# Lo operand tiles of a gated graph network begin 64 bytes past a 2 KB boundary

### Which function is being tuned?

```python
h = relu(layernorm(x))                       # x: (16, 512, 256)
for _ in range(3):
    a = einsum('nm,bmd->bnd', adj, h)
    av = concatenate([a, a], -1)
    z = sigmoid(av @ w3.T + w3_b + h @ u3.T + u3_b)
    r = sigmoid(av @ w4.T + w4_b + h @ u3.T + u3_b)
    hv = tanh(av @ w5.T + w5_b + (r * h) @ u5.T + u5_b)
    h = (1 - z) * h + z * hv
return x + h
```

### Which lines change?

Sixteen floats of space, `past_boundary`, are put behind `cand`, and the lo tiles that are streamed (`adjT_lo`, `hf_lo`, `a_lo`, `rh_lo`) are allocated behind it. They then begin 64 bytes past a 2 KB boundary. All other operand tiles, the streamed hi tiles and the weights `hn_hi`, `hn_lo`, `wT_hi` and `wT_lo` among them, still begin on one. No instruction is added, removed or reordered.

```diff
--- before.py
+++ after.py
@@ -37,7 +37,7 @@
         minus_ident = sb("minus_ident", [P, P])
         to_boundary = sb("to_boundary", [P, 224])
         adj_rows = sb("adj_rows", [P, M, N])
-        adjT_hi, adjT_lo = sb("adjT_hi", [P, M, N], F32R), sb("adjT_lo", [P, M, N], F32R)
+        adjT_hi = sb("adjT_hi", [P, M, N], F32R)
         w_rows = {n: sb(f"{n}_rows", [P, C, 2 * D]) for n in ("w4", "w3", "w5")}
         w_rows |= {n: sb(f"{n}_rows", [P, C, D]) for n in ("u3", "u5")}
         wT_hi = {n: sb(f"{n}T_hi", [P, C, D], F32R) for n in w_rows}
@@ -49,20 +49,24 @@
         hn_lo = [sb(f"hn_lo{s}", [P, M, D], F32R) for s in range(SETS)]
         hf = [sb(f"hf{s}", [P, C, N]) for s in range(SETS)]
         hf_hi = [sb(f"hf_hi{s}", [P, C, N], F32R) for s in range(SETS)]
-        hf_lo = [sb(f"hf_lo{s}", [P, C, N], F32R) for s in range(SETS)]
         h_blocks = sb("h_blocks", [P, 4, M, C, 32])
         h_nodes = sb("h_nodes", [P, 4, M, C, 32])
         f_blocks = sb("f_blocks", [P, 4, C, M, 32])
         f_feats = sb("f_feats", [P, 4, C, M, 32])
         h_last = [sb(f"h_last{s}", [P, C, N]) for s in range(SETS)]
-        a_hi, a_lo = sb("a_hi", [P, C, N], F32R), sb("a_lo", [P, C, N], F32R)
+        a_hi = sb("a_hi", [P, C, N], F32R)
         u_kept = sb("u_kept", [P, C, N])
         r_buf = sb("r_buf", [P, C, N])
         z_buf = sb("z_buf", [P, C, N])
         rh = sb("rh", [P, C, N])
-        rh_hi, rh_lo = sb("rh_hi", [P, C, N], F32R), sb("rh_lo", [P, C, N], F32R)
+        rh_hi = sb("rh_hi", [P, C, N], F32R)
         keep = sb("keep", [P, C, N])
         cand = sb("cand", [P, C, N])
+        past_boundary = sb("past_boundary", [P, 16])
+        adjT_lo = sb("adjT_lo", [P, M, N], F32R)
+        hf_lo = [sb(f"hf_lo{s}", [P, C, N], F32R) for s in range(SETS)]
+        a_lo = sb("a_lo", [P, C, N], F32R)
+        rh_lo = sb("rh_lo", [P, C, N], F32R)
         bias_cols = sb("bias_cols", [P, 5, C])
         gate_bias = sb("gate_bias", [P, 3, C])
         stats = sb("stats", [P, M, 6])
```

### What did one profiled run look like?

The page is one execution under the profiler, slowest core; times in us unless marked ns, Lnnn a source line. Parts: engine busy times, 40 slices in busy tenths (PEclk is TensorE's granted clock), DMA queues, the critical chain, the costliest instruction groups (busy, mean ns, idle before and its releaser), DMA issues.

```text
span 931.6 us, 12030 instructions
## 1 busy us (share of the span) xinstructions
PE 926.9 (100%) x4139; PEld 769.9 (83%) x4139; DVE 704.4 (76%) x1245; ACT 493.0 (53%) x814; POOL 24.2 (3%) x29
## 2 busy tenths in 40 slices
PE   9999999999999999999999999999999999999998
PEld 8888888888888888888888888888888888888887
DVE  7778877678777787778877688766887579875765
ACT  5655455555654455555554455555554555555543
POOL 3000000000000000000000000000000000000000
PEclk9999999999999999999999999999999999999999
DMA  6221332213322233232232313323233222332112
GB/s 233 84 91 52 124 142 91 90 68 133 115 90 100 78 115 113 90 113 89 91 135 80 122 72 105 130 76 112 90 113 128 75 90 90 125 123 67 46 46 91
DMA packets 55519, 93.55 MB, mean 100 GB/s; under 512 B 7248, under 2 KB 40528, under 8 KB 55376
## 3 DMA queue, kind: packets, MB, share of 16 engines
q1 hardware_dynamic: 55504, 93.35, 28.0%
HBM read 44.05 MB, written 40.89 MB: 91 GB/s over the span
## 4 chain that ended last, share of the span: by engine, by line
PE 100%; POOL 0%; DVE 0%; issue 0%; POOLq 0%
PE bank L370 98%; PE bank L468 1%; PE bank L554 1%; PE bank L427 0%; PE bank L440 0%; PE bank L383 0%; PE bank L392 0%; PE bank L414 0%; PE bank L406 0%; PE bank L401 0%; DVE x_out L832 0%; POOL ident L333 0%; POOL ident L330 0%; POOLq L333 0%; POOL minus_half L331 0%
## 5 line engine op out<-in xcount | busy, mean ns | idle before, releaser
L896 DVE TENSOR_TENSOR rh<-r_buf,hf 128x512 f32<-128x512 f32 x96 | 65.6, 691 | 131.7 <-ACT r_buf L652 131.7
L370 PE MATMUL bank<-adjT_hi,hn_hi 128*128 128x512 f32 x376 | 146.3, 389 | 0.0
L370 PE MATMUL bank<-adjT_lo,hn_hi 128*128 128x512 f32 x376 | 146.3, 389 | 0.0
L370 PE MATMUL bank<-adjT_hi,hn_lo 128*128 128x512 f32 x376 | 146.3, 389 | 0.0
L676 ACT ACTIVATE cand<-bank,gate_bias 128x512 f32<-128x512 f32 x94 | 64.9, 690 | 97.8 <-PE bank L370 97.8
L576 ACT ACTIVATE a_hi<-bank 128x512 fp32r<-128x512 f32 x96 | 56.7, 592 | 110.9 <-PE bank L370 108.7
L652 ACT ACTIVATE r_buf<-bank,gate_bias 128x512 f32<-128x512 f32 x96 | 66.2, 690 | 68.7 <-PE bank L370 68.7
L711 DVE TENSOR_TENSOR a_lo<-bank,a_hi 128x512 fp32r<-128x512 f32 x96 | 65.5, 683 | 43.9 <-ACT a_hi L576 43.9
L576 ACT ACTIVATE u_kept<-bank 128x512 f32<-128x512 f32 x96 | 57.4, 598 | 73.2 <-PE bank L370 73.2
L839 DVE TENSOR_TENSOR cand<-z_buf,cand 128x512 f32<-128x512 f32 x94 | 62.9, 670 | 26.8 <-ACT cand L676 26.7
L370 PEld LDWEIGHTS bank<-adjT_lo,hn_hi 128*128 128x128 f32 x376 | 70.6, 188 | 14.7
(11 more groups left out here) (115 smaller groups left out, 1869.9 us busy)
## 6 DMA issues: line engine op xcount, KB each, us to landing
h_bounce<-h_blocks SPq DMA_DIRECT2D x47, 512.0 KB, 2.6
h_nodes<-h_bounce SPq DMA_DIRECT2D x188, 128.0 KB, 2.8
x_in<-in_x SPq DMA_DIRECT2D x16, 512.0 KB, 4.4
x_out<-x_in SPq DMA_DIRECT2D x16, 512.0 KB, 2.8
f_bounce<-f_blocks SPq DMA_DIRECT2D x15, 512.0 KB, 2.6
f_feats<-f_bounce SPq DMA_DIRECT2D x60, 128.0 KB, 2.8
out<-x_out SPq DMA_DIRECT2D x14, 512.0 KB, 2.7
w_rows<-in_L_gnn_w_w SPq DMA_DIRECT2D x3, 512.0 KB, 8.1
```

The costliest lines, as they stand in the source:

```text
L370: last = pe.matmul(dst[:, :], w, m, start=start and i == 0, stop=stop and i == len(passes) - 1, skip_group_check=onto)
L896: dve.tensor_tensor(rh[:, c, :], r_buf[:, c, :], hf[s][:, c, :], ALU.mult).then_inc(rh_ready, 1)
```

### How long did it take before?

| What | Before |
|---|---|
| median of 3 runs | 933.35 us (933.3 to 933.58) |
| profiled execution, its own time | 933.35 us |
| span of its trace | 931.6 us |
| TensorE busy (PE) | 926.9 us, 4139 matmuls |
| weight loads (PEld) | 769.9 us |
| VectorE (DVE) | 704.4 us |
| ScalarE (ACT) | 493.0 us |
| granted TensorE clock, mean of the core | 1.0 |

### What was expected?

The prediction took TensorE to bound the kernel everywhere, through the distance between passes. It summed no terms: the likeliest case was no change at 933.3 us, with 17.8 us possible either way; range 915 to 946 us.

### Did it help?

The kernel now needs 2.3% more time.

The kernel with the change takes 954.72 us (median of 4 runs, 954.63 to 954.81) against 933.38 us before: 1.0228 times as long, with a 95% interval of 1.0213 to 1.0243. The profiled execution took 954.63 us, its span is 952.8 us.

The account below looks back on a forecast made before the run.

Parts of the forecast that it names:

- TensorE bounds the kernel, and only the distance of two passes can move its end: Whole span: TensorE's only wait is 1.5 us at the start; nothing on it waits for VectorE, which writes the moved tiles.
- The 13.3 ns that a pass takes beyond 512 cycles: Every TensorE pass: 226.7 ns, about 544 cycles for 512 columns; the extra 32 cycles alone could change, but looked fixed.
- the forecast of no change: Whole kernel: likeliest single case, 933.3 us, with chance 0.36 of staying within 0.2%.
- The rival on the slower side: Lo passes: a 2 KB stream crossing a boundary may restart midway, 13.3 ns each, adding 17.8 us; slower had chance 0.28.
- The bounds: 1,336 lo passes, one in three: at most 13.3 ns each, 17.8 us either way; range 915 to 946 us.
- The rival on the faster side: Lo passes: the shift clears an address clash, saving 13.3 ns each, 17.8 us, giving 915.5 us; faster had chance 0.36.

### Why was the prediction wrong?

The changed kernel takes 954.72 us against 933.38 us. The cause is that the lo streams lie 64 bytes off, within 512 bytes, against the other tiles that TensorE reads in the same and in neighbouring passes; each of the 4,008 passes of 512 columns then takes 232.0 instead of 226.7 ns on average, which is 21.4 us. The runs show this by moving nothing but tiles: with all operand tiles 64 bytes off together the kernel took 933.49 us, and with the lo streams 512 bytes off 933.50 us.

- **TensorE bounds the kernel, and only the distance of two passes can move its end.** Right. After, TensorE still waits 1.5 us in all, the granted clock is 1.0, and the growth of the mean distance gives the whole difference. That VectorE writes the moved tiles plays no part: its busy time is 705.5 us after 704.4 us.
- **The 13.3 ns that a pass takes beyond 512 cycles look fixed, since weights at different 512-byte offsets meet the streamed tile with no change of the distance.** This is the step that failed, and with it the forecast of no change at 933.3 us. The observation holds (weights at 512-byte steps cost nothing before), but it is blind for anything that repeats every 512 bytes, and the shift was 64. With the lo streams at 512 bytes the distance stayed 226.7 ns, at 64 bytes it became 232.0 and at 128 bytes 233.3. So the part beyond 512 cycles is not fixed: it grew from 13.3 to 18.7 ns. The prediction did say that no row shows a shift of 64 bytes; it gave slower the smallest chance, 0.28, all the same.
- **The rival on the slower side: a 2 KB stream that crosses a boundary restarts in its middle and pays 13.3 ns again, 951.2 us.** It came within 3.5 us of the time, but by luck, since the runs rule its mechanism out. Lo streams at 512 bytes cross the same boundary and cost nothing (933.50 us), and streams that all cross it, with their weights at the same 64 bytes, cost nothing either (933.49 us). With all streams, hi and lo, 64 bytes off against the weights the kernel took 942.18 us, less than with a third of them off.
- **The bounds: at most 13.3 ns for each of 1,336 lo passes, range 915 to 946 us.** Too small, and wrongly placed, and the range ended below the 951.2 us of the prediction's own rival. The loss comes to 21.34 us / 1,336 = 16.0 ns for each lo pass, and the trace shows it spread over all passes: the distance after a pass rose from 226.7 to 231.4 and 232.5 ns where a hi tile is streamed and to 232.2 ns where a lo tile is. With the weights alone moved by 64 bytes, no lo stream stood out, and every pass took 233.3 ns (959.94 us).
- **The rival on the faster side: a clash of addresses that the shift clears.** The sign was the other way: of the placements that were timed, those with a multiple of 512 bytes between all operand tiles, as in the kernel before, are the fastest.

The distance to the weights counts even where all streams begin alike: all streams 64 bytes past the weights' places cost 8.7 us, the weights 64 bytes past the streams' 26.4 us. If the passes paid it one by one, the lo streams of the changed kernel, a third of all, would pay 8.7 / 3 = 2.9 us (an estimate). All weights lie on the boundary there, so that this sum holds whichever load a lo stream meets. With lo streams and lo weights moved together, which keeps the distance within each pair that starts together and changes only from pass to pass, the loss was 17.7 us. So most of the 21.3 us hangs on the change of place between successive passes and, by this estimate, is more than a sum of what single pairs cost. Whether there the streams hinder each other, or a stream and the load of a neighbouring pass do so with an effect that lasts over several passes, stays open.

The Trainium skill, on its page "TensorE: Matmul & The Clock Gate" (section "Step-by-step: what each phase is for"), says that the engine reads the streamed operand and the weights by two independent ports, and that "Loading the next tile's weights doesn't steal SBUF read bandwidth from the running matmul." The run with the weights alone moved does not agree that the two are independent in time: with all streams still on a 2 KB boundary, each pass went from 226.7 to 233.3 ns. The measurement decides.

### What carries over to other kernels?

In a stream of fp32r passes that fills TensorE, place all operand tiles, streamed and weights, at the same offset within 512 bytes; 0 and 64 bytes for all gave the same time here, and a common one costs only the space of a filler. Steps between 128 and 512 bytes were not run, so that a smaller step than 512 may do. Look at the distances of matmul starts, not at TensorE's busy share: it was 100% in both kernels, and the waits were the same 1.5 us. A regularity seen at one step size (here 512 bytes) says nothing of smaller steps.

### What was unexpected in the hardware?

- The loss is periodic. With lo streams at 64 bytes the distances repeat to within 1 ns or so every 15 passes (3,480 ns), in all stages, whatever VectorE, ScalarE and the transfers do meanwhile. With the weights at 64 bytes each pass takes 233.3 ns, at 2.4 GHz 560 cycles in place of 544.
- The sign of the shift matters: streams 64 bytes past the weights' places give 228.9 ns a pass on average, with 231.7, 225.8 and 229.2 ns after the three passes of a triple, weights 64 bytes past the streams' 233.3 ns evenly.
- The same kernel with lo streams at 128 bytes ran at 959.85 to 960.05 us three times and once at 950.98 us with a granted clock of 0.999 to 1.0 in all four, as if it could fall into two patterns. No trace shows the faster run.
- The best mean distance seen, 226.7 ns, is still 13.3 ns over 512 cycles at 2.4 GHz. The Trainium skill, "TensorE: Matmul & The Clock Gate", section "Back-to-back issue gap", puts the isolated gap of a warm matmul of 512 columns at about 216 ns; no run here came to it with fp32r operands.
